# Edge scores added in PSUM by TensorE, the exponential read from there, and VectorE weighting all eight heads of a tile

### What does this kernel compute?

```python
scores = jnp.einsum('ehd,ehd->eh', q[row], k[col]) * scale + bias
m = jax.ops.segment_max(scores, row, num_segments=L)
p = jnp.exp(scores - m[row])
ssum = jax.ops.segment_sum(p, row, num_segments=L)
alpha = p / ssum[row]
out = jax.ops.segment_sum(alpha[:, :, None] * v[col], row, num_segments=L)
```

### What was edited?

TensorE adds `score` through an identity product onto biases and shifts, in one of two PSUM banks that alternate by group (6 and 7), and ScalarE reads the exponential's input from that bank; `zsc` and VectorE's addition are gone. TensorE's order becomes queries of the next group, shifts of the next group, scores of this group, aggregation of the group before. VectorE weights all eight heads of the first tile of a group, ScalarE the 24 heads of the other three tiles; the counts in the waits follow.

```diff
--- before.py
+++ after.py
@@ -55,7 +55,8 @@
 NGATHER = 4
 NSEL = 6
 SEL_AHEAD = 4
-DVE_HEADS = 7
+DVE_HEADS = H
+ACT_TILES = GT - 1
 NROW = 4
 HELD = (1, 3, 5, 6, 7)
 DIRECT = tuple(h for h in range(H) if h not in HELD)
@@ -126,7 +127,6 @@
         inv_degree = sb("inv_degree", [P, N])
         ohT = sb("ohT", [P, 2, GT, P], bf16)
         score = sb("score", [P, 2, GT * H])
-        zsc = sb("zsc", [P, 2, GT * H])
         prob = sb("prob", [P, 2, GT, H])
 
 
@@ -197,7 +197,7 @@
         code_parts = [(lo, min(lo + P, NT)) for lo in range(0, NT, P)]
         code_rows = inv_degree[:, :].bitcast(bf16).rearrange("p (s n) -> p s n", s=NROW)
         sums_ps = ps[:, 4:6, 0:HW]
-        shift_ps = ps[:, 7, 0:GT * H]
+        logit_ps = [ps[:, 6 + i, 0:GT * H] for i in range(2)]
 
         def held_until(m):
 
@@ -217,7 +217,7 @@
 
         def act_tiles(g, j):
 
-            return g * GT + (j + 1) - (2 if g == NG - 1 else 0)
+            return g * ACT_TILES + j - (1 if g == NG - 1 else 0)
 
         def dve_sel(g):
 
@@ -452,7 +452,7 @@
 
             def values_done(g):
                 sp.wait_ge(pv_made, g + 1)
-                sp.wait_ge(act_pv_made, (g + 1) * GT)
+                sp.wait_ge(act_pv_made, act_tiles(g, GT - 1))
 
             values_done(NG - 3)
             sp.dma_start(X[:, :, :], x.rearrange("(b p) c -> p b c", p=P)).then_inc(ld_x2, 16)
@@ -536,8 +536,9 @@
                         if j == 0:
                             pool.wait_ge(pv_made, old + 1)
                             pool.sem_inc(pool_go, 1)
-                        pool.wait_ge(act_pv_made, old * GT + (j + 1))
-                        pool.sem_inc(pool_go, 1)
+                        else:
+                            pool.wait_ge(act_pv_made, act_tiles(old, j))
+                            pool.sem_inc(pool_go, 1)
                     t = tile0(g) + j
                     nc.gpsimd.indirect_dma_start(
                         out=kvr[g % NGATHER][:, j, :], out_offset=None, in_=kv_table[:, :],
@@ -684,7 +685,7 @@
                 act.wait_ge(z_made, g + 1)
                 if g >= 2:
                     act.wait_ge(pv_made, g - 1)
-                nc.scalar.activation(prob[:, g % 2, :, :].rearrange("p j h -> p (j h)"), zsc[:, g % 2, :],
+                nc.scalar.activation(prob[:, g % 2, :, :].rearrange("p j h -> p (j h)"), logit_ps[g % 2],
                                      ACT.Exp).then_inc(p_made, 1)
 
             def act_values(g):
@@ -1037,10 +1038,9 @@
 
             def logits(g):
                 dve.wait_ge(prod_done, g * 2 + 2)
+                if g >= 2:
+                    dve.wait_ge(z_made, g - 1)
                 vec.tensor_reduce(score[:, g % 2, :], prod_h, AX.X, ALU.add).then_inc(summed, 1)
-                dve.wait_ge(summed, g + 1)
-                dve.wait_ge(shift_got, g + 1)
-                vec.tensor_tensor(zsc[:, g % 2, :], score[:, g % 2, :], shift_ps, ALU.add).then_inc(z_made, 1)
 
             def flush(g, i):
                 step = units(g)[i][0]
@@ -1479,14 +1479,18 @@
                 last.then_inc(q_ps, 1)
 
             def shifts(g, at):
-                if g:
-                    pe.wait_ge(z_made, g)
-                mm(shift_ps.rearrange("p (j h) -> p j h", j=GT), ident[:, :], recs[:, tile0(g):tile0(g) + GT, 2:RW],
+                if g >= 2:
+                    pe.wait_ge(p_made, g - 1)
+                mm(logit_ps[g % 2].rearrange("p (j h) -> p j h", j=GT), ident[:, :], recs[:, tile0(g):tile0(g) + GT, 2:RW],
                    start=True, stop=False)
                 for j in range(GT):
-                    last = mm(shift_ps[:, j * H:(j + 1) * H], ohT[:, g % 2, j, :], shift[:, at[j // 2], :],
-                              start=False, stop=j == GT - 1)
+                    last = mm(logit_ps[g % 2][:, j * H:(j + 1) * H], ohT[:, g % 2, j, :], shift[:, at[j // 2], :],
+                              start=False, stop=False)
                 last.then_inc(shift_got, 1)
+
+            def add_scores(g):
+                pe.wait_ge(summed, g + 1)
+                mm(logit_ps[g % 2], ident[:, :], score[:, g % 2, :], start=False, stop=True).then_inc(z_made, 1)
 
             def aggregate(g):
                 for i, (step, lo, hi) in enumerate(units(g)):
@@ -1516,10 +1520,10 @@
                     queries(g + 1, 0, at)
                 if g + 1 < NG:
                     queries(g + 1, 1, at)
+                    shifts(g + 1, at)
+                add_scores(g)
                 if g:
                     aggregate(g - 1)
-                if g + 1 < NG:
-                    shifts(g + 1, at)
             aggregate(NG - 1)
 
 
```

### What did one profiled run look like?

How to read it: one execution, slowest core, us unless ns; L and a number is a source line. 1 busy time by engine, 2 the same in 40 slices (tenths; PEclk the granted TensorE clock), 3 DMA queues, 4 the chain that set the end, 5 groups by cost and what they waited for, 6 DMA issues and landing times.

```text
span 1419.9 us, 19184 instructions
## 1 busy us (share of the span) xinstructions
PE 1243.3 (88%) x4784; PEld 682.1 (48%) x4784; DVE 997.4 (70%) x1635; ACT 702.0 (49%) x2330; POOL 654.5 (46%) x717
## 2 busy tenths in 40 slices
PE   3599666665587999999999999799999999998997
PEld 2445222221233676676776776544444444443443
DVE  7524799996789999999999999586230154124067
ACT  2204476663485999999999999522100100110010
POOL 5777777777142788888888887000000000000030
PEclk9799899998899999999999999999999999999999
DMA  9813011111042999999999999700100002000001
GB/s 326 241 61 124 6 13 13 11 9 8 6 137 94 312 340 344 336 343 339 346 347 344 349 344 324 258 30 0 59 27 33 0 0 74 1 0 0 0 16 44
DMA packets 116473, 200.93 MB, mean 142 GB/s; under 512 B 53536, under 2 KB 62496, under 8 KB 116128
## 3 DMA queue, kind: packets, MB, share of 16 engines
q0 software_dynamic: 47360, 145.06, 28.8%
q1 hardware_dynamic: 69024, 54.84, 13.6%
HBM read 184.44 MB, written 15.41 MB: 141 GB/s over the span
## 4 chain that ended last, share of the span: by engine, by line
PE 59%; POOL 17%; issue 9%; DVE 9%; DMA 3%; ACT 2%; DVEq 1%; SPq 0%; POOLq 0%; ACTq 0%
POOL records L521 17%; PE ps L1504 12%; PE ps L1574 12%; PE ps L1478 9%; PE ps L1549 4%; PE ps L1589 4%; PE ps L1587 4%; PE ps L1563 4%; DVE score L1040 3%; DMA records<-PV,row_i 2%; PE ps L1538 2%; PE ps L1601 2%; PE ps L1599 2%; PE ps L1455 1%; DVE PR L1035 1%
## 5 line engine op out<-in xcount | busy, mean ns | idle before, releaser
L521 POOL DMA_INDIRECT records<-PV,row_i x256 | 266.2, 1040 | 92.0 <-issue 89.5
L581 POOL TENSOR_TENSOR Xw<-Xw,VECw 128x512 f32<-128x512 f32 x8 | 11.4, 1454 | 478.8 <-PE ps L1589 478.8
L1478 PE MATMUL ps<-W,ohT 128*128 x816 | 189.1, 382 | 8.4 <-DVE PR L1035 5.8
L1574 PE MATMUL ps<-CT,Xw 128*128 128x512 f32 x384 | 167.9, 600 | 2.3 <-DVE Xw L913 2.3
L542 POOL DMA_INDIRECT KV<-kv_table,dst_i x136 | 132.1, 971 | 68.4 <-PE ps L1458 31.7
L1040 DVE TENSOR_REDUCE score<-PR 128x32 f32<-128x2048 f32 x68 | 154.7, 2276 | 0.0
L595 ACT ACTIVATE std<-var_e 128x1 f32<-128x1 f32 (+2 forms) x35 | 7.1, 204 | 249.4 <-DVE var_e L891 249.4
L1478 PEld LDWEIGHTS ps<-W,ohT 128*128 128x128 bf16 x816 | 77.6, 98 | 89.9 <-issue 12.4
L1421 PE MATMUL ps<-PR,oh_b 128*128 128x512 bf16 x272 | 70.1, 403 | 56.8 <-DVE PR L998 30.0
L1574 PEld LDWEIGHTS ps<-CT,Xw 128*128 128x128 f32 x384 | 73.9, 193 | 95.4 <-issue 91.9
L656 ACT ACTIVATE TR<-iota_c,recs 128x128 bf16<-128x128 int16 x272 | 87.3, 390 | 43.8 <-DMA recs<-records 34.3
(11 more groups left out here) (275 smaller groups left out, 2349.1 us busy)
## 6 DMA issues: line engine op xcount, KB each, us to landing
inv_degree<-codes SPq DMA_DIRECT2D x68, 128.0 KB, 4.7
W<-weights_t SPq DMA_DIRECT2D x6, 1024.0 KB, 6.5
kv_table<-PR SPq DMA_DIRECT2D x8, 516.0 KB, 2.9
Xw<-in_x SPq DMA_DIRECT2D x2, 2048.0 KB, 11.2
records<-PV,row_i POOLq DMA_INDIRECT x256
weights_t<-ACC SPq DMA_DIRECT2D x3, 1024.0 KB, 6.7
weights_t<-KV SPq DMA_DIRECT2D x3, 1024.0 KB, 6.5
KV<-kv_table,dst_i POOLq DMA_INDIRECT x136, 6.0
```

What stands on the lines that cost most here:

```text
L521: nc.gpsimd.indirect_dma_start(out=records[:, :], out_offset=bass.IndirectOffsetOnAxis(ap=row_i[:, t:t + 1], axis=0), in_=rec_src[:, t, :] ...
L1478: last = mm(ps[:, j, :], ohT[:, g % 2, j, :], Qs[:, s, at[half], :], start=s == 0, stop=s == 2)
L1574: last = mm(bank, X[:, b, m % KC * P:(m % KC + 1) * P], CT[:, b, m // KC * HALF:(m // KC + 1) * HALF], start=b == 0, stop=b == NB - 1)
```

### How fast was the old version?

| what | value |
|---|---|
| median of three runs (lowest to highest) | 1419.41 us (1417.74 to 1423.05) |
| the profiled execution: its own time, its span | 1421.88 us, 1419.9 us |
| granted TensorE clock, mean of the span | 0.97 |
| TensorE matmul busy | 1243.3 us, 88% |
| VectorE busy | 997.4 us, 70% |
| ScalarE busy | 702.0 us, 49% |
| GpSimd busy | 654.5 us, 46% |
| DMA moved | 200.93 MB, 142 GB/s over the span |

### Faster or slower?

The edit cost 5.9% of the run time.

The changed kernel takes 1502.84 us (median; 1500.87 to 1506.02) against 1419.46 us: ratio 1.059, 95% interval 1.057 to 1.061. It is 83 us slower. The profiled execution has a span of 1501.5 us.

A forecast was written before the change was run, and what follows sets the result against it. TensorE was taken to bound the loop at about 6.6 us a group, 0.15 above today's 6.45; 68 x 0.15 is 10 us, which gave 1430 us, with a range of 1412 to 1448 us.

The forecast's parts named there:

- the work of the product: Rival in the attention loop: a full TensorE pays for the added product, its weight loads and its waits; no chance given.
- the late exponential: Rival in the attention loop: the exponential now waits for TensorE, so ScalarE, buffers and gathers come late; no chance given.
- The step that failed: New product's wait for VectorE's sums: only the first groups idle; over once TensorE runs behind VectorE.
- The product's cost: TensorE's added float32 identity product of 32 columns per group, with weight loads less hidden and one more wait: 0.2 to 0.3 us.
- The total of 1430 us: Whole kernel: TensorE needs about 6.6 us a group, 0.15 above 6.45, which is 10 us over 68 groups.
- ScalarE buys nothing: ScalarE in each group: loses one of 25 copies, about 0.24 us, but does not end the period.
- VectorE nets nothing: VectorE in each group: loses the 32-column addition, 0.11 us, and gains a 65-column head, about 0.09 us.
- The strongest way to the other side: Loop: product hides at 0.1 us, VectorE ends the period and saves 0.15 us a group: 1409 us; chance 0.15 for over 0.5% faster.
- Outside the loop: Everything before and after the attention loop of 68 groups: claimed to stay as it was.

### Why was the prediction wrong?

The direction was right, the size was not: 1430 us with a range of 1412 to 1448 us was forecast, and 1502.84 us was measured, against 1419.46 us before (ratio 1.059). The small price that the forecast put on the added product was nearly right; a wait that it put at nothing made up most of the loss.

**The main cause** is a ring over two engines. The change puts the product that waits for VectorE's sums of group g ahead of TensorE's aggregation of group g-1. VectorE flushes that aggregation (adds it from PSUM to its block's accumulator) ahead of its next weighting of V and its next sums, for which the next product waits. The chain of waits shows the round: product 0.41, aggregation 3.60, flush 0.62, weighting 0.69, sums 2.21 and 0.17 of hand-overs, 7.70 us a group where it had been 6.45 in the same window. The loop took 519.1 in place of 438.6 us, 80.5 of the 81.6 us between the spans.

**What the runs showed for it.** The old kernel with nothing but the new order of TensorE took 1518.23 us (ratio 1.0692, 1.066 to 1.0725). The new kernel with the product moved into the middle of the aggregation took 1429.8 us (1.0074, 1.005 to 1.0098). The new kernel with VectorE's flush moved behind its sums took 1435.07 us (1.0101, 1.0071 to 1.0131). With the ring alone closed the time is lost; cut at either engine, all but 10 to 16 us of it are back, with the product, both banks and the eight heads in place. That refutes the work of the product and the late exponential as main causes.

**The step that failed** is the one on the new product's wait for VectorE's sums, which was put at nothing but in the first groups: "once TensorE runs behind VectorE this wait is already over". It took the falling behind as sure. TensorE could only fall behind if VectorE ran on by itself, and VectorE did not: its flush stands ahead of its sums and needs the aggregation that the wait itself had held back. TensorE stood 0.89 us and VectorE 1.4 us in every group (23.2 and 36.3 us in 26 groups) up to the end. With the flush behind the sums the sentence is true: the product waited 1.7 us in the whole loop, and inside a block TensorE ran without a gap at 6.65 us a group. The prediction compared the work of each engine, and the dependency that goes round, 7.70 us, was longer than the work of any.

**The product's cost**, estimated at 0.2 to 0.3 us of TensorE a group, was about right: with the ring open the period of TensorE was 6.65 us, 0.31 above its own 6.34 of before. With the product in the middle of the aggregation the timeline divides the 0.31: 0.14 for the product itself and 0.17 on the aggregation, all of it behind the first instruction of each half, where 0.30 us pass to the next start and not 0.22. One half stands behind the product and the other behind the shifts, so about 0.08 us come from the new place of the shifts and not from the product. Why the first instruction takes longer was not tested. The weight loads are a candidate: they took 190 ns for the float32 aggregation against 97 to 98 ns for the bfloat16 queries, and what now stands ahead of each half is shorter than a float32 load: the product fills 0.14 us and the last shift 0.03. The Trainium skill, TensorE: Matmul & The Clock Gate, section Weight-path perf modes, says that the fast weight load is on for 128 weights of a type other than float32, and the two durations agree with that.

**The total of 1430 us** is what the kernel takes with the product in the middle of the aggregation (1429.8 us), and there the loop took 448.7 us where it took 438.6 before, 0.15 us a group, as in the forecast's sum. That is partly luck. TensorE's added 0.31 us is over the upper end of the estimate, and part of it went into pauses that TensorE had before: 16 times, 5.8 us in all, it waited ahead of the queries for VectorE's products, and with the product added 2 times, 2.7 us.

**ScalarE buys nothing, VectorE nets nothing.** So the prediction put ScalarE's one copy less, and VectorE's lost addition against its eighth head. No run took either apart; the rows agree. ScalarE's waits for the exponential's input grew from 5.6 us to 42.8 us in 200 us without being in the chain. VectorE's weighting of eight heads took 0.69 us against 0.62 for seven, 0.07 for the 0.09 forecast. In the ring these 0.07 us were part of the round, which the prediction did not have.

**The strongest way to the other side**, a product that hides at 0.1 us and gives 1409 us, did not come: with the ring open the product alone filled 0.14 us, 0.17 more came on the aggregation, and TensorE, not VectorE, ended the period.

**Outside the loop** 1.1 us are left. The loop is taken here from VectorE's first sum to its last. Ahead of the first the changed kernel was 2.8 us shorter, which lies within scatter: the six profiled kernels are alike up to there and start it between 453.1 and 458.0 us. Behind the last sum it was 3.9 us longer. There the last two aggregations ran at a low TensorE clock, as these windows of the changed kernel show (us of the window, busy us of PE, PEld, DVE, ACT, POOL, then the granted clock, DMA share, GB/s):

```profile
976.00:983.00 7.00, 6.41 (x18) 5.07 (x18) 0.54 (x1) 4.14 (x17) 0.00 (x0) 0.57 0.79 244
983.00:990.00 7.00, 4.84 (x15) 3.80 (x15) 1.92 (x3) 0.00 (x0) 0.00 (x0) 0.76 0.98 358
```

TensorE had stood for 3.70 us before the last product, and the aggregations took 6.18 and 5.42 us, where the last two of the kernel before took 3.74 each at a clock of 1.00, 4.1 us more in all. The clocks of 0.57 and 0.76 are means over stretches at both levels: it was 0.50, which is 1.2 GHz, from 975.2 to 981.9 us and from 985.5 to 988.7 us, and 1.00, 2.4 GHz, between them and behind.

### What carries over to other kernels?

Before a wait is moved ahead of other work in an engine's program order, follow that work's result through the other engines until it comes back, and sum the round: here 7.7 us against 6.65 us of work on the fullest engine. Busy shares of the kernel before cannot show this. In a trace the mark of it is two engines that wait for each other once per iteration while none is full. A small operation that waits belongs between pieces of independent work, where its input is ready and its consumer is not yet starved: ahead of the aggregation it cost 83 us in all, in the middle 10 us, and behind it 60 us (a single run), since the exponential (0.21 us), ScalarE's 24 copies (5.89), the last tile's aggregation (1.14) and the product (0.15) then form a ring of 7.47 us with their hand-overs.

### What was unexpected of the hardware?

The float32 product of 32 columns (two instructions) fills 0.14 us in the chain of waits when it stands between running aggregation matmuls and 0.25 us between the small shift products and the aggregation; where TensorE had waited ahead of it, 0.41 us pass in the chain (704.73 to 705.14) before the aggregation counts. The same two-instruction bias product went from 0.14 to 0.41 us when it had to wait, in the old kernel with the new order. The first float32 instruction of 260 columns behind such a small product, or behind the four shift products, holds the next one back to 0.30 us, where 0.22 us pass between all others and 0.22 us passed behind the bfloat16 queries too.
